# Row sets of 32 and 128, direct sums for v, and a shared last scaling in a graph attention layer on eight cores

**Profiler page.** One profiled execution on the slowest core, in us unless ns is written; L12 is line 12 of the kernel. 1 busy time (PEld: TensorE's weight loads), 2 busy tenths in 40 slices (PEclk: granted clock), 3 DMA queues, 4 the chain that ended last, 5 costly groups with the idle time before them and its releaser, 6 DMA issues.

```text
span 146.9 us, 2138 instructions; the slowest of 8 cores (144.6 to 146.9 us)
## 1 busy us (share of the span) xinstructions
PE 134.3 (91%) x680; PEld 123.3 (84%) x680; DVE 114.9 (78%) x249; ACT 73.1 (50%) x151; POOL 22.4 (15%) x66
## 2 busy tenths in 40 slices
PE   7853999999999999999999999999999999999910
PEld 7423899999999999999999999999999677777900
DVE  3343798999999999989899999996894585655773
ACT  3334547557666656565656566634450639131240
POOL 7940001111211111111000000000000000134160
PEclk9999599999999999999999999999999999999996
DMA  4989999687555445374823432000000000001103
GB/s 65 253 241 328 319 338 298 162 237 188 138 132 134 135 124 158 120 248 76 260 91 128 124 90 71 4 0 0 2 0 0 0 4 0 0 5 57 58 0 116
DMA packets 10820, 17.28 MB, mean 118 GB/s; under 512 B 1713, under 2 KB 5249, under 8 KB 10809
## 3 DMA queue, kind: packets, MB, share of 16 engines
q1 hardware_dynamic: 7065, 11.61, 28.0%
q0 software_dynamic: 3744, 5.54, 13.6%
HBM read 16.29 MB, written 0.85 MB: 117 GB/s over the span
## 4 chain that ended last, share of the span: by engine, by line
PE 84%; DMA 6%; DVE 2%; POOL 2%; SPq 1%; issue 1%; POOLq 0%; ACT 0%; DVEq 0%
PE bank L472 27%; PE bank L488 13%; PE bank L489 13%; PE bank L490 13%; DMA x_own<-x_dram 6%; PE bank L521 5%; PE bank L523 4%; PE bank L522 4%; POOL moment L315 2%; SPq L252 1%; PE bank L502 1%; PE bank L455 1%; PE bank L457 1%; PE bank L514 1%; DVE q L723 1%
## 5 line engine op out<-in xcount | busy, mean ns | idle before, releaser
L472 PE MATMUL bank<-adj,x_hi 128*128 128x416 f32 x104 | 37.4, 359 | 3.5 <-DVE x_lo L576 3.5
L472 PE MATMUL bank<-adj,x_lo 128*128 128x416 f32 x104 | 36.9, 355 | 0.0
L488 PE MATMUL bank<-e_hi,x_hi 128*128 128x416 f32 x104 | 36.4, 350 | 0.0
L489 PE MATMUL bank<-e_lo,x_hi 128*128 128x416 f32 x104 | 36.4, 350 | 0.0
L490 PE MATMUL bank<-e_hi,x_lo 128*128 128x416 f32 x104 | 36.4, 350 | 0.0
L349 ACT ACTIVATE e_hi<-u,c_col 128x416 fp32r<-128x416 f32 x26 | 16.7, 644 | 33.2 <-DVE u L601 29.2
L472 PEld LDWEIGHTS bank<-adj,x_hi 128*128 128x128 f32 x104 | 19.8, 191 | 4.3 <-issue 4.0
L279 POOL DMA_DIRECT2D adj<-adj_t_dram x26 | 13.9, 560 | 51.6 <-DVE u L601 39.5
L472 PEld LDWEIGHTS bank<-adj,x_lo 128*128 128x128 f32 x104 | 19.9, 192 | 0.5 <-issue 0.2
L490 PEld LDWEIGHTS bank<-e_hi,x_lo 128*128 128x128 f32 x104 | 19.5, 188 | 0.2
L489 PEld LDWEIGHTS bank<-e_lo,x_hi 128*128 128x128 f32 x104 | 19.5, 188 | 0.2
(11 more groups left out here) (105 smaller groups left out, 160.4 us busy)
## 6 DMA issues: line engine op xcount, KB each, us to landing
stage<-x_dram SPq DMA_DIRECT2D x22, 256.0 KB, 3.6
adj<-adj_t_dram POOLq DMA_DIRECT2D x26, 208.0 KB, 6.8
q<-w_sa_t_dram SPq DMA_DIRECT2D x4, 256.0 KB, 4.6
x_own<-x_dram SPq DMA_DIRECT2D x4, 256.0 KB, 10.2
stage<-w_gcnb_dram SPq DMA_DIRECT2D x4, 256.0 KB, 3.7
stage<-w_sa_dram SPq DMA_DIRECT2D x4, 256.0 KB, 2.9
out_dram<-y SPq DMA_DIRECT2D x3, 208.0 KB
w_row<-w_gate_row_dram SPq DMA_DIRECT2D x2, 256.0 KB, 15.3
```

The costliest lines, as they stand in the source:

```text
L472: ins = nc.tensor.matmul(z2[k][:, 0:OWN], part[:, d], adj[:, j % ADJ_RING, :], start=(j == 0 and part is hi), stop=(j == LAST and part is lo))
L488: nc.tensor.matmul(z1[k][:, 0:OWN], hi[:, d], e_hi[:, s, :], start=(j == 0), stop=False)
L489: nc.tensor.matmul(z1[k][:, 0:OWN], hi[:, d], e_lo[:, s, :], start=False, stop=False)
```

**Starting point.**

| | before |
|---|---|
| median of three runs | 148.24 us (148.09 to 148.51) |
| the profiled execution | 148.74 us, span 146.9 us on its slowest core |
| TensorE busy | 134.3 us, 91% of the span |
| VectorE busy | 114.9 us, 78% |
| ScalarE busy | 73.1 us, 50% |
| granted TensorE clock, 13.5 to 26.0 us | 0.86 of full speed |
| granted TensorE clock, 26.0 to 137.3 us | 1.00 |
| share of the chain of waits | TensorE 84%, DMA 6%, VectorE 2%, GpSimd 2% |

**Computes.**

```python
def _L0_gnn_ref(x, adj_a, adj_b, W_sa, a_sa, W_gcnb, b_gcnb, Wa, ba, Wb, bb):   # adj_a = adj_b = adj, 0/1
    type_sum_a, type_sum_b = adj_a @ x, adj_b @ x
    attn_a = sigmoid(concatenate([type_sum_a, x], axis=1) @ Wa.T + ba)
    attn_b = sigmoid(concatenate([type_sum_b, x], axis=1) @ Wb.T + bb)
    h = x @ W_sa
    scores = (h @ a_sa[0, :512])[:, None] + (h @ a_sa[0, 512:])[None, :]
    e = where(adj_a != 0, exp(-leaky_relu(scores, 0.01)), 0.0)
    attn = e / (sum(e, axis=1, keepdims=True) + 1e-05)
    return sigmoid(attn_a * (attn @ h) + attn_b * (adj_b @ (x @ W_gcnb) + b_gcnb))
out = layernorm(x + _L0_gnn_ref(...))      # x: 3327 x 512, fp32
```

**Change tried.** v is summed straight into two banks, spread already, by broadcast weights. z2's first six tiles run as a high and a low half. The first w_t load goes over ScalarE's queue. The own rows become one set of 32 and three of 128; the set of 32 stacks the high and low parts in one matmul (`project_low`), and ScalarE moves the lower partitions up (`shifted`). Residual rows and left terms are fetched again in that layout. All gate dots come before z1's end. The row sums are split and turned by fp32r matmuls. In the last chunk ScalarE takes the root, both engines scale and two queues store; GpSimd scales the third chunk.

```diff
+    LOW = OWN % P
+    ROW0 = [OWN - LOW] + [P * n for n in range(CHUNKS - 1)]
+    COUNT = [LOW] + [P] * (CHUNKS - 1)
+    SHARES = (slice(0, 5 * D // 8), slice(5 * D // 8, D))
...
# sync: behind the last tile load
+            for c, row, first, among, count in RESIDUAL:
+                sp.dma_start(l_own[row:row + count, c:c + 1], l_col[among:among + count, first:first + 1]) \
+                    .then_inc(l_moved, 16)
+            for c, row, first, among, count in RESIDUAL:
+                sp.dma_start(x_res[row:row + count, c, :], x[first, among:among + count, :]).then_inc(res_loaded, 16)
...
# gpsimd, third chunk
+            nc.gpsimd.tensor_scalar(yt, yt, m[:, 0:1], m[:, 6:7], ALU.subtract, ALU.mult).then_inc(third_ready, 1)
# scalar
+            nc.scalar.dma_start(w_t[:, 0, :], w_sa_t[0]).then_inc(w_t_loaded[0], 16)
...
+            act.wait_ge(l_moved, 16 * len(RESIDUAL))
+            nc.scalar.activation(row_up[:, :], l_own[:, :], ACT.Exp, scale=-SLOPE / STEEP).then_inc(row_up_ready, 1)
             act.wait_ge(esum_steps, TILES)
...
+            nc.scalar.copy(shifted[0][0:LOW, :], z2[0][LOW:2 * LOW, :]).then_inc(p2_shifted, 1)
...
+            nc.scalar.copy(shifted[1][0:LOW, :], z1[0][LOW:2 * LOW, :]).then_inc(p1_shifted, 1)
...
+            act.wait_ge(moments[last], 2)
+            nc.scalar.activation(m[:, 3:4], m[:, 2:3], ACT.Sqrt).then_inc(rooted, 1)
...
+            nc.scalar.activation(yb, yb, ACT.Copy, scale=m[:, 6:7]).then_inc(last_by_act, 1)
+            nc.scalar.dma_start(out_rows[ROW0[last]:ROW0[last] + P, SHARES[1]], yb).then_inc(stored, 16)
# tensor
...
+                    nc.tensor.matmul(v_l_bank[:, :], left_hi, w_t_hi[:, o, :], start=first, stop=False)
+                    nc.tensor.matmul(v_l_bank[:, :], left_lo, w_t_hi[:, o, :], start=False, stop=False)
+                    nc.tensor.matmul(v_r_bank[:, :], right_hi, w_t_hi[:, o, :], start=first, stop=False)
+                    nc.tensor.matmul(v_r_bank[:, :], right_lo, w_t_hi[:, o, :], start=False, stop=False)
...
-                    ins = nc.tensor.matmul(row_sums[:, c, :], rows[0:ROWS, c * CH:(c + 1) * CH], fold[0:ROWS, :],
+                    ins = nc.tensor.matmul(row_sums[0:COUNT[c], c, :], rows[0:2 * FOLD, ROW0[c]:ROW0[c] + COUNT[c]],
+                                           fold_w[0:2 * FOLD, :], start=True, stop=True)
+            def project_low(into, hi, h, done):
+                both, only = slice(OWN - LOW, OWN + LOW), slice(OWN - LOW, OWN)
+                nc.tensor.matmul(into[0:2 * LOW, :], hi[:, 0, both], w_hi[:, h, 0, :], start=True, stop=False)
+                for k in range(KT):
+                    nc.tensor.matmul(into[0:LOW, :], hi[:, k, only], w_lo[:, h, k, :], start=False, stop=False)
+                    if k > 0:
+                        ins = nc.tensor.matmul(into[0:2 * LOW, :], hi[:, k, both], w_hi[:, h, k, :], start=False,
+                                               stop=(k == KT - 1))
...
             sum_v()
-            sum_z2(0)
-            spread_v(1, v_l_bank, v_l_spread)
-            spread_v(0, v_r_bank, v_r_spread)
-            sum_z2(1)
-            sum_z2(2)
+            for j in range(3):
+                first_z2(j)
+                second_z2(j)
+            first_z2(3)
             spread_l()
+            second_z2(3)
# vector
...
+            split_lo(0)
+            dve.wait_ge(v_l_summed, 1)
+            left(0)
+            for c in range(1, CHUNKS - 1):
+                split_lo(c)
+                left(c)
+            left(CHUNKS - 1)
...
+                nc.vector.reciprocal(m[:, 4:5], m[:, 2:3]).then_inc(moments[c], 1)
+                nc.vector.tensor_scalar(yb, yb, m[:, 0:1], None, ALU.subtract).then_inc(centred, 1)
+                dve.wait_ge(rooted, 1)
+                nc.vector.reciprocal(m[:, 5:6], m[:, 3:4]).then_inc(moments[c], 1)
+                nc.vector.scalar_tensor_tensor(m[:, 6:7], m[:, 3:4], m[:, 4:5], m[:, 5:6], ALU.mult, ALU.add) \
+                    .then_inc(moments[c], 1)
+                nc.vector.tensor_scalar(ya, ya, m[:, 0:1], m[:, 6:7], ALU.subtract, ALU.mult).then_inc(last_ready, 1)
```

More of the change, by code:

```diff
@@ L40 @@
 SPLIT_AHEAD = 7
-WARM = 8
+WARM = 9
 ROWS = 5
+FOLD = 32
 def own_layout(nodes):
@@ L127, in adj_resnorm_kernel @@
         den_w = sb("den_w", [P, ROWS], F32R)
-        rows = sb("rows", [P, OWN])
-        fold = sb("fold", [P, 3])
+        rows = sb("rows", [P, OWN], F32R)
+        fold_w = sb("fold_w", [P, 4], F32R)
+        l_own = sb("l_own", [P, CHUNKS])
         gate_x = sb("gate_x", [P, CHUNKS, 2])
@@ L139, in adj_resnorm_kernel @@
         factor = sb("factor", [P, 3])
-        z1_hi, z1_lo = (t[:, 0:KT, 0:OWN] for t in (x_hi, x_lo))
+        z1_hi, z1_lo = x_hi[:, 0:KT, 0:OWN + LOW], x_lo[:, 0:KT, 0:OWN]
+        x_res = x_own
+        shifted = [stage[:, n, :] for n in range(2)]
         w_t = q
@@ L192, in adj_resnorm_kernel @@
         moments = [sem(f"moments{c}") for c in range(CHUNKS)]
-        chunk_ready, centred, last_ready = sem("chunk_ready"), sem("centred"), sem("last_ready")
-        block = ctx.enter_context(nc.Block())
+        res_loaded, l_moved, sums_zero, z2_low_ready, z1_low_ready, p2_shifted, p1_shifted, q_first, mix_first = (
+            sem(n) for n in ("res_loaded", "l_moved", "sums_zero", "z2_low_ready", "z1_low_ready", "p2_shifted",
+                             "p1_shifted", "q_first", "mix_first"))
+        chunk_ready, third_ready, centred, rooted, last_ready, last_by_act = (
+            sem(n) for n in ("chunk_ready", "third_ready", "centred", "rooted", "last_ready", "last_by_act"))
+        block = ctx.enter_context(nc.Block())
+        out_rows = out.rearrange("c p d -> (c p) d")
+        RESIDUAL = []
+        for c in range(CHUNKS):
+            done = 0
+            while done < COUNT[c]:
+                first, among = divmod(ROW0[c] + done, CH)
+                count = min(CH - among, COUNT[c] - done)
+                RESIDUAL.append((c, done, first, among, count))
+                done += count
         def raw(n):
@@ L250, in _ @@
             sp.dma_start(a_col[:, :, :], a_sa).then_inc(a_loaded, 16)
-            for k in range(KT):
+            for k in range(1, KT):
                 sp.dma_start(w_t[:, k, :], w_sa_t[k]).then_inc(w_t_loaded[k], 16)
@@ L262, in _ @@
                 load(n)
[L263 to L269, removed]
+            sp.wait_ge(hi_ready, CHUNKS)
+            sp.wait_ge(lo_ready, CHUNKS)
+            sp.wait_ge(l_dots, CHUNKS)
+            sp.wait_ge(r_dots, CHUNKS)
+            sp.wait_ge(l_own_zero, 1)
+            for c, row, first, among, count in RESIDUAL:
[3 more added lines that the diff above has]
+                sp.dma_start(x_res[row:row + count, c, :], x[first, among:among + count, :]).then_inc(res_loaded, 16)
+            for c in range(CHUNKS - 1):
+                if c < CHUNKS - 2:
+                    sp.wait_ge(chunk_ready, c + 1)
+                else:
+                    sp.wait_ge(third_ready, 1)
+                sp.dma_start(out_rows[ROW0[c]:ROW0[c] + COUNT[c], :], y[0:COUNT[c], c, :]).then_inc(stored, 16)
+            sp.wait_ge(last_ready, 1)
+            sp.dma_start(out_rows[ROW0[CHUNKS - 1]:ROW0[CHUNKS - 1] + P, SHARES[0]], y[:, CHUNKS - 1, SHARES[0]]).then_inc(stored, 16)
             sp.wait_ge(stored, 16 * (CHUNKS + 1))
@@ L286, in _ @@
             pool.wait_ge(ident_ready, 1)
[L287 to L290, removed]
+            nc.gpsimd.memset(l_own[:, :], 0.0).then_inc(l_own_zero, 1)
+            nc.gpsimd.memset(rows[0:2 * FOLD, :].bitcast(F32), 0.0).then_inc(rows_zero, 1)
             nc.gpsimd.memset(den_col[:, 0:ROWS - 1], 0.0).then_inc(den_col_ready, 1)
@@ L299, in _ @@
             pool.wait_ge(consts_ready, 4)
-            for c in range(CHUNKS):
-                m = moment[0:CH, c, :]
-                half, three_halves, minus = (factor[0:CH, n:n + 1] for n in range(3))
+            for c in range(CHUNKS - 1):
+                m = moment[0:COUNT[c], c, :]
+                half, three_halves, minus = (factor[0:COUNT[c], n:n + 1] for n in range(3))
                 steps = [
@@ L312, in _ @@
                 ]
-                for n, (dst, in0, in1, op) in enumerate(steps if c < CHUNKS - 1 else steps[:1]):
+                for n, (dst, in0, in1, op) in enumerate(steps if c < CHUNKS - 2 else steps[:6]):
                     pool.wait_ge(moments[c], 2 + n)
                     nc.gpsimd.tensor_tensor(dst, in0, in1, op).then_inc(moments[c], 1)
+            c = CHUNKS - 2
+            m, yt = moment[0:COUNT[c], c, :], y[0:COUNT[c], c, :]
+            pool.wait_ge(moments[c], 8)
+            nc.gpsimd.tensor_scalar(yt, yt, m[:, 0:1], m[:, 6:7], ALU.subtract, ALU.mult).then_inc(third_ready, 1)
         @block.scalar
@@ L376, in _ @@
             split_hi(0)
[L377 to L382, removed]
+            act.wait_ge(v_r_summed, 1)
             nc.scalar.copy(v_r[:, :], v_r_bank[:, :]).then_inc(v_r_ready, 1)
-            split_hi(4)
```

(187 more changed lines are left out.)

139 lines of the change are left out of this document (75 added, 64 removed).

**Estimate beforehand.** The prediction took TensorE to bound the kernel nearly throughout (84% of the chain of waits): 3.6 + 2.2 + 1.2 = 7.0 us less, half a microsecond given back for a partly lower clock, leaves 141.7 us, range 140.2 to 144.0.

**Outcome.** Faster: a run takes 4.2% less time than it did.

| | before | after |
|---|---|---|
| median | 148.17 us (147.97 to 148.51) | 141.62 us (141.47 to 143.13) |
| the profiled execution | 148.74 us, span 146.9 us | 141.47 us, span 139.6 us |
| spans of the eight cores | 144.6 to 146.9 us | 138.8 to 139.6 us |
| slowest core: z1 begins | 26.04 us | 21.64 us |
| last product taken up by VectorE | 140.17 us | 133.52 us |

The ratio of the times is 0.9579, 95% interval 0.9511 to 0.9646: 6.55 us less. Two executions further down, one of 145.40 us with v spread again and one of 145.45 us with the whole head as before, ran in a slower state, in which cores of one die show a lower granted clock, and are left out of those medians. Both traces are of core 7, the slowest. Their spans differ by 7.3 us, more than the medians, because the profiled execution of before lay 0.57 us over its median and that of after 0.15 us under it.

A forecast was written before the change was run, and what follows sets the result against it.

The forecast's parts named there:

- the head: Stretch up to z1: z1 begins near 22.4 us against 26.04, 3.6 us less, needing TensorE at full clock.
- the projections: Products after z1: 96 of 0.23 us become 88, 1.8 us; turning row sums gives 0.4; together 2.2 us less.
- the end: After the last product, 6.7 us: splitting last scaling and store, dropping the GpSimd root, saves about 1.2 us.
- a partly lower clock: TensorE before z1: extra matmuls may not prevent the lower clock, about 1.6 us lost if not; half a microsecond allowed.
- z2 begins at about 12.7 us: Start of z2: on the first tile's high part alone, 0.8 us earlier than 13.54 us.
- The four spreads go and the row dots begin early: Before z1: four spreads of 0.43 us each go; row dots follow the first split at 13.4 us, not 16.88.
- The table load for the root hides: At the end: the root's table load, 1.28 us for the first table, should hide behind DVE's statistics.
- The way to slower: After z1: refetched residual rows and left terms land late, ScalarE waits ahead of z1's copies; 150 us; slower chance 0.04.

**Why the total was right, and which steps missed.**

The prediction was 141.7 us, from 3.6 us in the head, 2.2 in the projections and 1.2 at the end, less half a microsecond for a partly lower clock; 141.62 us were measured. By the traces the terms are 4.40, 2.25 and 0.65 us, and nothing was given back: 7.3 us instead of 6.5. That the total still came within 0.1 us is luck: the head gave 0.8 us more and the clock took 0.5 us less than forecast, the end gave 0.55 us less, and the two traces differ by 0.7 us more than the medians, chiefly because the profiled execution of before lay 0.57 us over its median.

**The main cause is the head: z1 begins on the latest core at 21.5 us instead of 25.9.** With the whole head put back and all else left changed, the kernel took 145.79 us, so by this run the head is worth 4.2 of the 6.55 us. By another way it is 3.7, an estimate: from z1's begin on the latest core to the end it takes 122.9 us before and 120.0 after, which leaves 25.3 and 21.6 us of the medians. On the slowest core z2 begins 1.83 us sooner, and the stretch from z2 to z1 shrinks from 12.34 to 9.77 us: before, four spreads took 1.71 us of it, at the lower pace, and the first eight z2 matmuls 2.45 us instead of 1.50.

- *z2 begins at about 12.7 us, on the high part of the first tile.* It began at 11.71, and hardly by the high part: with z2's tiles whole it began at 10.8 to 12.0 us on the eight cores, against 10.8 to 11.7. What ends last ahead of z2 on the slowest core is now the sums of v, doubled to 24 matmuls of 0.23 us that start when w_t comes. The first rows of x were taken up there at 9.51 us instead of 12.05, so nothing waited for the split. The first low part of the exponentials was done at 21.22 us instead of the 22.3 forecast, and z1 followed z2 without a wait. This 1.0 us at z2's begin makes up the 0.8 by which the head's 4.4 exceed the 3.6. The prediction took the sums for filling, gave the moved first load no term, and did not see that the sums become the head of the chain and that this load thereby decides: with only that load moved back to the sync queue the kernel took 143.80 us, and the first rows of x were taken up at 10.2 to 11.9 us on the eight cores instead of 8.7 to 10.9.
- *The four spreads go and the row dots begin early.* Right, and by more than the 13.4 us forecast: the first dot came at 11.67 instead of 16.88 us. With v summed once and spread again the kernel took 143.29 us, 1.7 more, and its slowest core, alone of the eight, ran its spreads and first z2 steps at the lower pace.
- *Half a microsecond goes back to a partly lower clock.* This term was nothing: after the change four z2 matmuls take 0.75 us from the first on, the full pace, on the slowest core, and no core ran z2 at the lower one. Three sums on core 5 took 0.40 to 0.43 us each, but z2 there began when the first rows of x were split. It was a matter of how TensorE is fed: with the first load back on the sync queue a gap of 1.66 us opened behind the opening constants on the slowest core and seven matmuls took 0.43 us each; five more constants in that gap brought 1.5 of the 2.2 us back. The Trainium skill, in "TensorE: Matmul & The Clock Gate", section "Seeing it yourself", warns that the recorded clock events can be unreliable; the trace agrees: with the first load back on the sync queue the granted clock of 5 to 10 us reads 1.00 on a core whose matmuls took 0.43 us there.
- *Projections: eight products fewer at 0.23 us, and 0.4 us from turning the row sums.* Right: 2.25 us against 2.2, at an unchanged 0.23 us a matmul and 0.45 us for the turn. This term was read from the traces; it was not tried by itself.
- *End: 1.2 us from the root on ScalarE and the shared scaling and store.* This term was mis-sized: 0.65. Statistics and root gave 0.56, but sharing the last scaling and store gave 0.09, because the store's own latency stays: the last one is issued 2.3 us ahead of the end of the span before and 2.45 after. Issued at 137.08 and 137.15 us, the last two landed 1.9 and 2.1 us later although the first moves 160 KB and the second 96. The Trainium skill, in "DMA: Bandwidth & Descriptors", section "Anatomy of one DMA", puts about 2.0 us of fixed cost on a transfer, for GpSimd's path; these two, from SyncE's and ScalarE's queues, took about as long.
- *The table load for the root hides.* Right: it ran from 134.47 to 135.75 us behind ScalarE's last tanh, and the root began at 135.86, when the variance was ready. The Trainium skill, in "ScalarE: Activation LUTs", section "What ACT_TABLE_LOAD costs", gives 1283 ns, as the trace does, and 1380 ns for draining besides; here the root followed 0.11 us behind the load, so that part did not show.
- *The way to slower: residual rows fetched again land late and hold up ScalarE after z1.* It did not come: they were issued at 94.2 to 97.0 us, and the first dot that uses them ran at 105.47, ahead of z1's end.

What each part of the head is worth alone does not add up: put back singly, the spreads cost 1.7 us, the load 2.2 and the whole steps 1.1 (a loss within the spread of the times), together 5.0 against 4.2 for all three. Each is set by whichever of eight cores is latest; that each hides some of the others was not tried. How much of the old head's loss was the clock alone stays open: with constants put into the wait of the kernel before it took 148.01 us, as before; seven cores then ran z2 at full pace, but on the one whose load came last z2 began 1.04 us later and gained 0.99 us by the pace.

**What to carry to other kernels.**

Work moved into an engine's wait becomes the new head of the chain when what the engine waited for comes sooner than that work ends; find what starts the work, and feed that first. When a time is the slowest core's, price a step on the latest core, where a gap and the lower pace behind it can cost more than the work that was moved. An end made of small steps and a store shrinks by its steps, not by dividing the store.

**What the runs showed of the hardware.**

- With the first load on the sync queue, gaps of 1.01 and 1.66 us between the opening constants and the first sum went with 0.43 us instead of 0.23 for seven matmuls, on two of eight cores; the others had gaps of up to 0.94 us and were at 0.23 us after one matmul. A gap alone does not decide: in the changed kernel core 7 stood 1.34 us between two sums and went on at 0.23 us, and core 5, with no gap in the trace, ran three sums at 0.40 to 0.43 us.
- A weight operand broadcast from one column ran at 0.23 us for 512 columns, as a full one does.
- With the first load of w_t on ScalarE's queue the first rows of x, still on SyncE's, were taken up at 8.7 to 10.9 us over the eight cores; with it on SyncE's queue, in the same kernel, at 10.2 to 11.9.
- GpSimd took 2.08 us to scale 128 x 512 fp32 values that ScalarE scales in 0.82 us; it was done at 135.98 us and did not set the end.
